# Rows stage: VectorE makes h's and two tap groups' low parts ahead of splitting the transform matrices

**Trace summary.** The page is one execution under the profiler, slowest core; times in us unless marked ns, Lnnn a source line. Parts: engine busy times, 40 slices in busy tenths (PEclk is TensorE's granted clock), DMA queues, the critical chain, the costliest instruction groups (busy, mean ns, idle before and its releaser), DMA issues.

```text
span 271.1 us, 4239 instructions; the slowest of 8 cores (268.8 to 271.1 us)
## 1 busy us (share of the span) xinstructions
PE 260.8 (96%) x1512; PEld 227.7 (84%) x1512; DVE 200.9 (74%) x438; ACT 150.1 (55%) x269; POOL 85.3 (31%) x94
## 2 busy tenths in 40 slices
PE   8979999999999999989999999999999999999992
PEld 7869999998888788867888888888888888888981
DVE  2888777755358675954965888787989959999884
ACT  1567888874447645536747434647253754233693
POOL 3046666604667453010000054100094100290410
PEclk9999999999999999999999999999999999999997
DMA  5784555004887353365410051120410300004013
GB/s 139 217 192 126 148 148 147 2 0 126 244 248 233 112 154 121 101 172 156 118 39 0 0 155 33 50 76 2 107 47 2 105 11 1 2 1 116 2 39 116
DMA packets 18713, 25.84 MB, mean 95 GB/s; under 512 B 2052, under 2 KB 11908, under 8 KB 18692
## 3 DMA queue, kind: packets, MB, share of 16 engines
q1 hardware_dynamic: 17984, 25.36, 33.1%
q10 hardware_dynamic: 708, 0.20, 0.3%
HBM read 19.27 MB, written 6.29 MB: 94 GB/s over the span
## 4 chain that ended last, share of the span: by engine, by line
PE 81%; DMA 8%; DVE 5%; ACT 2%; issue 1%; SPq 1%; ACTq 0%
PE gl_gate L1593 33%; PE gl_work L1593 14%; PE gl_gate L1615 8%; PE gl_work L496 5%; PE gl_work L510 4%; PE gl_work L1615 3%; PE gl_gate L496 3%; DMA x<-xT 3%; PE gl_gate L476 2%; DMA gl_spectra_in<-products_f 2%; DMA tr_taps<-taps 2%; PE gl_work L1689 1%; PE gl_work L476 1%; PE gl_work L1702 1%; PE gl_work L1806 1%
## 5 line engine op out<-in xcount | busy, mean ns | idle before, releaser
L934 POOL TENSOR_TENSOR gl_rstd<-gl_moments,gl_eps 128x4 f32<-128x4 f32 x3 | 1.7, 555 | 82.8 <-DVE gl_moments L1439 82.8
L765 POOL TENSOR_TENSOR hf_low<-spectra,hf_high 128x512 fp32r<-128x512 f32 x14 | 19.3, 1382 | 24.0 <-ACT hf_high L955 23.9
L321 POOL TENSOR_TENSOR tr_taps_low<-tr_taps,tr_taps_high 128x512 fp32r<-128x512 f32 (+1 forms) x11 | 17.1, 1550 | 11.6 <-DVE tr_taps_high L431 11.6
L1593 PE MATMUL gl_gate<-x_high,w_hh_high 128*128 128x512 f32 (+1 forms) x46 | 17.9, 389 | 0.0
L384 DVE TENSOR_TENSOR taps_spectrum_low<-gl_work,taps_spectrum_high 128x448 fp32r<-128x448 f32 x24 | 14.8, 622 | 4.0 <-ACT taps_spectrum_high L343 3.7
L1593 PE MATMUL gl_gate<-gl_nmp_high,w_ih_high 128*128 128x512 f32 (+1 forms) x46 | 17.8, 386 | 0.0
L955 ACT ACTIVATE hf_high<-spectra 128x512 fp32r<-128x512 f32 x14 | 8.8, 630 | 16.0 <-PE gl_gate L1615 15.8
L1593 PE MATMUL gl_gate<-x_low,w_hh_high 128*128 128x512 f32 (+1 forms) x46 | 17.6, 382 | 0.0
L1593 PE MATMUL gl_gate<-x_high,w_hh_low 128*128 128x512 f32 (+1 forms) x46 | 17.5, 381 | 0.0
L343 ACT ACTIVATE taps_spectrum_high<-gl_work 128x448 fp32r<-128x448 f32 x24 | 14.1, 586 | 6.2 <-PE gl_work L496 5.3
L1593 PE MATMUL gl_gate<-gl_nmp_high,w_ih_low 128*128 128x512 f32 (+1 forms) x46 | 17.5, 380 | 0.0
(11 more groups left out here) (346 smaller groups left out, 887.3 us busy)
## 6 DMA issues: line engine op xcount, KB each, us to landing
products_f<-yf_out SPq DMA_DIRECT2D x16, 256.0 KB, 3.5
gl_spectra_in<-products_f SPq DMA_DIRECT2D x6, 512.0 KB, 4.2
tr_taps<-taps SPq DMA_DIRECT2D x7, 384.0 KB, 5.3
tr_taps<-taps SPq DMA_DIRECT2D x8, 256.0 KB, 3.9
tr_x<-xT SPq DMA_DIRECT2D x8, 256.0 KB, 4.9
x<-xT SPq DMA_DIRECT2D x4, 512.0 KB, 5.7
w_ih_raw<-w_ihT SPq DMA_DIRECT2D x4, 384.0 KB, 5.2
adj<-adjT SPq DMA_DIRECT2D x4, 256.0 KB, 5.1
```

The source lines that it names most:

```text
L321: pool.tensor_tensor(taps_low_in[q % 2][:, cut], taps_in[q % 2][:, cut], taps_high_in[:, cut].bitcast(F32), ALU.subtract).then_inc(s_il, 1)
L765: engine.tensor_tensor(hf[f % 2][1], spectra[:, :, 2 * f:2 * f + 2, :], hf[f % 2][0].bitcast(F32), ALU.subtract).then_inc(done, 1)
L1593: mm = nc.tensor.matmul(out_, l, r_, start=first and j == 0, stop=last and j == len(calls) - 1)
```

**Starting point.**

| | before |
|---|---|
| measured, median of 3 | 272.88 us (272.43 to 273.03) |
| profiled execution, its own time | 272.94 us |
| span of its slowest core (core 0) | 271.1 us |
| spans of the 8 cores | 268.8 to 271.1 us |
| PE busy in 14 to 18 us | 2.25 of 4.00 us |
| PE busy in 18 to 54 us | 36.00 of 36.00 us |
| chain: one raw group of tap transforms (4 matmuls) | 0.76 us |
| chain: conv1 of one batch (6 matmuls and the bias) | 0.73 + 0.12 us |
| chain: one split group of tap transforms (6 matmuls) | 0.66 us |
| chain: dft of one pair (12 matmuls) | 1.42 us |

**Reference program.**

```python
xc = jnp.transpose(x, (0, 2, 1))                    # x: 128 batches x 128 nodes x 256
h = _bn(_conv1d(xc, conv1_w, 0), bn1...)            # 256 x 256, one tap
h = jax.nn.relu(h)
h = _bn(_conv1d(h, conv2_w, 8), bn2...)             # 256 x 256, 17 taps
x_conv = jnp.transpose(jax.nn.relu(h + xc), (0, 2, 1))
```

**Patch.** VectorE's order after the split of conv1's weights is changed. Before: split tap matrix, split row matrix, h low of pair 0, taps low of groups 5 to 8, taps high of pair 2 (first chunk), taps low of group 9, taps high of pair 2 (second chunk), h low of pair 1. After: h low of pair 0, taps low of groups 5 and 6, split row matrix, split tap matrix, taps low of group 7, taps high of pair 2 (first chunk), taps low of groups 8 and 9, taps high of pair 2 (second chunk), h low of pair 1. The two counts SETUP and TAPS_SPLIT are exchanged with the order of the splits, and ScalarE and VectorE wait for TAPS_SPLIT before they write h of pair 1 over the raw tap matrix.

```diff
-TAPS_SPLIT = 13
-SETUP = 15
+SETUP = 13
+TAPS_SPLIT = 15
...
             for b in batches:
                 b += 2 * q
                 act.wait_ge(s_c, b + 1)
-
+                if q == 1:
+                    act.wait_ge(s_w, TAPS_SPLIT)
                 if q >= 2:
...
-        dve.wait_ge(s_tdft, 16)
-        chain = rounded_parts(dve, chain, tdft_parts[0][:], tdft_parts[1][:], tdft[:])
-        assert chain[1] == TAPS_SPLIT
-        dve.wait_ge(s_dft, 16)
-        chain = rounded_parts(dve, chain, dft[0][:], dft[1][:], dft_raw[:])
-        assert chain[1] == SETUP
...
         h_low(0)
-        taps_low(groups(1)[:-1])
+        taps_low(groups(1)[:OFIRST])
+        dve.wait_ge(s_dft, 16)
+        chain = rounded_parts(dve, chain, dft[0][:], dft[1][:], dft_raw[:])
+        assert chain[1] == SETUP
+        chain = rounded_parts(dve, chain, tdft_parts[0][:], tdft_parts[1][:], tdft[:])
+        assert chain[1] == TAPS_SPLIT
+        taps_low(groups(1)[OFIRST:OFIRST + 1])
         taps_in_high(2, 0)
-        taps_low(groups(1)[-1:])
+        taps_low(groups(1)[OFIRST + 1:])
         taps_in_high(2, 1)
+        dve.wait_ge(s_w, TAPS_SPLIT)
         h_low(1)
```

**After the run.** The kernel needs nearly the same time, 0.41% less.

| | before | after |
|---|---|---|
| measured median | 273.04 us (21 runs) | 271.87 us (21 runs) |
| ratio after / before, undisturbed runs | | 0.9959, 95% interval 0.9945 to 0.9973 |
| span of the slowest core, profiled | 271.1 us (core 0) | 269.7 us (core 4) |
| spans of the 8 cores, profiled | 268.8 to 271.1 us | 267.6 to 269.7 us |

The change makes the kernel 0.41% faster, about 1.1 us. (The ratio leaves out executions in which one die ran at a lower clock; the medians do not.)

A forecast was written before the change was run, and what follows sets the result against it. TensorE, busy without a gap from 18 us, was taken as the bound: 1.75 us gained, less a new 1.0 us wait and perhaps 0.05 us, brings 0.7 us to the end: 272.15 us, range 271.4 to 272.9 us.

The forecast's parts named there:

- The gap goes, and TensorE gains 1.75 us up to the next batch's conv1: Rows stage: TensorE's 1.75 us gap before group 8 goes; next batch's conv1 ends at 20.8 us against 22.6 before.
- The 19.9 us: Rows stage, TensorE: group 9, both conv1 of pair 1 and the dft of pair 0 end near this time.
- Then 1.0 us is given back waiting for the third pair's split taps: Before group 10: TensorE newly waits 1.0 us for pair 2's split taps, starting at about 21.85 us in place of 22.61.
- the landing of the first chunk: Pair 2's taps: first chunk, sent at about 13.7 us and taking 5.3 us, lands at about 19.1 to 19.3 us.
- Taking one low part fewer ahead of the cast saves nothing while the taps are not there: VectorE before pair 2's cast: taking group 7 alone ahead of it saves nothing while the data are not there.
- The rest carries through: Behind group 10: TensorE has no gaps; 0.75 us less perhaps 0.05 us for h's low part leaves 0.7 us.
- Slower, as GpSimd's second subtract delays the tap matrix: Tap split meets GpSimd's second x subtract; group 10 starts a microsecond later than before: 273.9 us; slower had chance 0.08.

**Why the prediction was nearly right, and which term was off.**

**The main cause.** Before, TensorE stood 1.75 us before the transform of tap group 8, because the PSUM bank it needed had not been emptied: VectorE was still splitting two transform matrices, and took the bank's low part only behind them. The change empties the banks first. Moving the splits alone removed that gap and took 0.30% off the time (ratio 0.9970, 0.9957 to 0.9984); the whole change takes off 0.41% (ratio 0.9959, 0.9945 to 0.9973). Below, "the stretch" is the time from the first matmul of tap group 5 to that of group 10, read in one execution of each kernel: 9.75 us before and 8.52 us after, in the mean of the cores.

**Of the gap, 1.04 us was a collision, the rest the order.** The prediction set VectorE's 1.47 us subtract beside GpSimd's 1.27 us one but did not price the overlap. With VectorE's order left alone and only GpSimd held back until the splits were done, that subtract took 0.42 us, the gap fell to 0.71 us and the kernel was 0.35% faster (ratio 0.9965, 0.9949 to 0.9980). Its time is not clearly apart from the whole change's, so most of the gain could be had from either engine. The trace shows what collides: both subtracts read only SBUF. VectorE's subtracts that read a PSUM bank take 0.60 to 0.63 us with or without GpSimd beside them. The Trainium skill, page "SBUF — State Buffer", section "Who interferes with whom", says that a VectorE instruction with two SBUF inputs contends with a GpSimd one that reads SBUF, that the lock is exclusive and the order of issue decides who is blocked, and that a VectorE instruction with at most one SBUF input outside the 2-port modes does not contend. The trace agrees in all three: 1.47 against 0.42 us; GpSimd began first, at 14.22 against 14.31 us, and VectorE's subtract ended 0.29 us behind GpSimd's (15.78 against 15.49 us); and the 0.6 us of the PSUM reads is unchanged. So the change did two things at once: it put the bank reads first, and it placed them where they can run beside GpSimd.

**The gap goes, and TensorE gains 1.75 us up to the next batch's conv1:** right. Groups 7 and 8 run as one piece on every core, and without the new wait the mean stretch is 8.05 us (8.52 less 0.47), 1.70 us shorter. The 19.9 us that the prediction gave for the end of the first pair's transform was 0.2 us early, as it ended at 21.9 us before; the sum did not use it.

**Then 1.0 us is given back waiting for the third pair's split taps:** right as a mechanism, mis-sized. Group 10 needs these taps: they come by a 384 KB transfer (the chunk), VectorE's cast makes their high part, and GpSimd's subtract the low part. The 1.0 us is the term that was off: measured were 0 to 0.97 us over the cores, 0.47 us in the mean. The prediction took one transfer, 5.3 us on core 0 before, for the landing of the first chunk on every core, and put it at 19.1 to 19.3 us, where 13.7 us for the start and 5.3 us make 19.0 us. VectorE's cast at 19.34 us had followed the subtract before it without a wait for the transfer. After the change the same transfer took 3.5 to 5.8 us over the eight cores. The two cores that had it after 5.7 and 5.8 us waited 1.0 us and gained 0.75 us on the stretch, the forecast's number, but with a transfer 0.4 to 0.5 us longer than the one it was worked out from. Five others had it in time for the cast to start at once, waited at most 0.3 us and gained 1.4 to 1.7 us; the eighth, whose cast stood 0.72 us for the taps and then met GpSimd, gained 1.0 us. The mean gain is 1.23 us where 0.75 us was forecast.

**Taking one low part fewer ahead of the cast saves nothing while the taps are not there:** right where the chunk lands late, but the prediction took that for every core. Where the taps are there, that low part delays the cast. With it put back ahead of the cast, the stretch was 8.82 us and not 8.31 us on cores with an early chunk. The kernel then gained 0.30% and not 0.41%, a difference that the intervals of the two times do not resolve. Made alone in the kernel before, this part gained nothing (ratio 1.0007).

**The landing, tested.** With the transfer issued at about 10 us in place of about 14 us no core's cast waited for it, the waits of 1.0 us before group 10 vanished, and the mean stretch fell from 8.52 to 8.26 us. Four cores had no wait left; the other four waited 0.34 to 0.52 us, since x of the third pair, sent behind the taps in that run, now kept GpSimd from them. The landing's share shows cleaner between two cores of the changed kernel whose tap matrix subtract took 0.39 us on both: the one that had the chunk after 5.8 us needed 9.01 us for the stretch, the one that had it after 3.8 us needed 8.02 us.

**The rest carries through:** right. From group 10 to the next stage every core took 37.58 us before and 37.63 to 37.68 us after, a loss of 0.1 us or less where 0.05 us was set aside, and 1.23 us of stretch became about 1.1 us of time. Forecast were 272.15 us, measured 271.87 us.

**Slower, as GpSimd's second subtract delays the tap matrix:** the collision came on five cores, with 1.36 to 1.47 us for a subtract that takes 0.39 us alone, but it did not cost the microsecond that this way to slower set. It held ScalarE's h of the second pair by up to 0.7 us, and TensorE shows no wait for that. It also held the cast of the taps. Where the chunk landed late that was free: the stretch was 9.00 us with the collision and 9.01 us without it. On the four cores with the collision and the chunk in time TensorE waited 0.24 to 0.31 us before group 10, and on the one core that had the chunk in time and no such collision it did not wait. So it cost about 0.3 us there, an estimate from comparing cores; no run held it apart.

**What to carry to other kernels.**

When an engine stands before a PSUM bank, look at what the engine that empties it does just before, and put work that nobody awaits behind it. Look also at what runs beside each of those instructions on GpSimd: an SBUF-only subtract that takes three times as long as one like it elsewhere is a sign of a collision, and either engine can be moved out of it. And before pricing a wait that ends with a transfer, read that transfer on every core; one core's landing is a sample, not the size.

**What the runs showed of the hardware.**

The same 384 KB transfer, issued at the same point of the same program, took 3.3 to 6.3 us over the eight cores of one execution of the kernel before, and 3.5 to 5.8 us after. The cores do not keep their places: core 3 had 3.3 us before and 4.3 us after, core 5 had 6.3 us and then 3.5 us.

A race of a few hundredths of a microsecond decides who is held. On core 4 after the change GpSimd began at 17.43 us, VectorE's subtract at 17.50 us, and it took 1.47 us. With the splits moved and the cast left where it was, VectorE began 0.03 us ahead on core 7. There its subtract took 0.40 us, and GpSimd's, 1.28 us alone, took 1.52 us:

```profile
19.12 0.40 DVE L76 TENSOR_TENSOR tr_tap_dft_low<-tr_tap_dft,tr_tap_dft_high 128x224 fp32r<-128x224 f32 x1
...
19.15 1.52 POOL L327 TENSOR_TENSOR tr_x_low<-tr_x,tr_x_high 128x512 fp32r<-128x512 f32 x1 [1.38 <-ACT tr_x_high L338]
```

On core 7 of the changed kernel VectorE began first by 0.32 us, and its subtract took 0.39 us; the cast that came next was held instead, and took 1.20 us:

```profile
17.18 0.39 DVE L76 TENSOR_TENSOR tr_tap_dft_low<-tr_tap_dft,tr_tap_dft_high 128x224 fp32r<-128x224 f32 x1
17.48 0.62 DVE L385 TENSOR_TENSOR taps_spectrum_low<-gl_work,taps_spectrum_high 128x448 fp32r<-128x448 f32 x1
18.02 1.20 DVE L425 CAST tr_taps_high<-tr_taps 128x768 fp32r<-128x768 f32 x1
```

Core 7 had the shortest stretch of the changed kernel, 8.02 us. It pays 0.65 us in the cast itself, where the cores whose subtract is held pay 1.0 us ahead of it.
